# Two cross-attention loops: probabilities turned two units behind the scores instead of one

**Profile.** How to read it: one execution, slowest core, us unless ns; L and a number is a source line. 1 busy time by engine, 2 the same in 40 slices (tenths; PEclk the granted TensorE clock), 3 DMA queues, 4 the chain that set the end, 5 groups by cost and what they waited for, 6 DMA issues and landing times. The chain is left out here.

```text
span 3458.1 us, 43154 instructions
## 1 busy us (share of the span) xinstructions
PE 2302.2 (67%) x15033; PEld 1537.0 (44%) x15036; DVE 2228.4 (64%) x5522; ACT 1133.5 (33%) x2306; POOL 866.1 (25%) x665
## 2 busy tenths in 40 slices
PE   5577767765856996465746856777757465466657
PEld 3455555554635774122524633566743154111134
DVE  4999999997446554677385648333333554599941
ACT  3343434342322443322123633133321132333324
POOL 2212222221411000342001202222202130398900
PEclk8788889886867998657867978788868687698978
DMA  4111111110001441000002300000000000000000
GB/s 158 52 60 60 56 61 67 55 64 31 18 27 64 166 172 70 0 0 0 0 8 79 103 22 0 1 1 1 1 19 25 0 1 26 0 0 0 0 0 13
DMA packets 37552, 128.23 MB, mean 37 GB/s; under 512 B 4320, under 2 KB 6496, under 8 KB 31456
## 3 DMA queue, kind: packets, MB, share of 16 engines
q1 hardware_dynamic: 37344, 125.56, 9.7%
HBM read 78.35 MB, written 47.19 MB: 36 GB/s over the span
## 5 line engine op out<-in xcount | busy, mean ns | idle before, releaser
L2618 POOL TENSOR_TENSOR sub_drive<-sub_delta_u,xn_tok 128x512 f32<-128x512 f32 x192 | 359.1, 1897 | 128.5 <-ACT xn_tok L2599 98.4
L2587 PE MATMUL banks<-sub_state_out,ident 128*128 128x512 f32 x384 | 270.3, 797 | 161.4 <-DVE sub_state_out L2638 160.4
L912 DVE MATCH_REPLACE8 sub_topk_work<-sub_topk_best,sub_topk_work 128x256 f32<-128x256 f32 x896 | 356.7, 410 | 0.0
L2628 DVE TENSOR_TENSOR_SCAN sub_state<-sub_decay,sub_drive 128x512 f32<-128x512 f32 x192 | 327.2, 1706 | 45.4 <-ACT sub_decay L2607 45.4
L905 DVE MAX8 sub_topk_best<-sub_topk_work 128x8 f32<-128x256 f32 x896 | 312.9, 412 | 0.0
L958 POOL TENSOR_TENSOR sub_probs<-sub_probs,sub_topk_work 128x1024 f32<-128x1024 f32 x32 | 75.5, 2359 | 583.4 <-ACT sub_topk_work L533 583.4
L2587 PEld LDWEIGHTS banks<-sub_state_out,ident 128*128 128x128 f32 x384 | 72.6, 230 | 333.3 <-DVE sub_state_out L2638 331.9
L173 PE MATMUL banks<-xn_feat,weights 128*128 128x512 f32 x320 | 155.6, 649 | 47.7 <-PEq L79 35.4
L410 PE MATMUL banks<-fold,sub_own_out 128*128 128x64 f32 x128 | 32.4, 365 | 223.5 <-DVE sub_own_out L583 223.5
L791 PE MATMUL banks<-ctx_feat,weights 128*128 128x256 f32 x512 | 149.6, 446 | 12.1 <-ACT weights L832 12.1
L2607 ACT ACTIVATE sub_decay<-sub_delta,sub_neg_a 128x504 f32 x192 | 130.0, 712 | 68.8 <-DVE sub_state L2628 68.8
(11 more groups left out here) (518 smaller groups left out, 5490.7 us busy)
## 6 DMA issues: line engine op xcount, KB each, us to landing
kv<-weights SPq DMA_DIRECT2D x144, 256.0 KB, 2.0
sub_kv_pairs<-kv SPq DMA_DIRECT2D x32, 1024.0 KB, 7.0
kv<-weights SPq DMA_DIRECT2D x16, 512.0 KB, 2.6
sub_kv_pairs<-kv SPq DMA_DIRECT2D x16, 512.0 KB, 3.6
ctx_feat<-in_ctxT SPq DMA_DIRECT2D x1, 4096.0 KB, 16.1
sub_kv_pairs<-kv SPq DMA_DIRECT2D x16, 256.0 KB, 3.9
weights<-in_w SPq DMA_DIRECT2D x1, 3771.0 KB, 11.8
weights<-in_w SPq DMA_DIRECT2D x1, 3263.0 KB, 10.6
```

The costliest lines, as they stand in the source:

```text
L912: step(nc.vector.match_replace(work[:, g % 2, i, :], best[:, i, :], src[:, i, :], NEG))
L2587: nc.tensor.matmul(k.banks[:, c, :], k.ident[:, :], part[:, i % NP, :], start=(n == 0), stop=(n == STATES - 1)).then_inc(k.sem("parts_used ...
L2618: nc.gpsimd.tensor_tensor(drive[:, i % ND, :], du[:, c, cols], brow[:, n % (AHEAD + 1), :], ALU.mult).then_inc(k.sem("drive_ready"), 1)
L2628: nc.vector.tensor_tensor_scan(state[:, i % NS, :], decay[:, i % NB, :], drive[:, i % ND, :], 0.0, ALU.mult, ALU.add).then_inc(k.sem("scan ...
```

**Old kernel.**

- time, median of 3 runs: 3453.41 us (3452.53 to 3456.43)
- profiled execution: time, span: 3459.9 us, 3458.1 us
- whole span, busy: PE, DVE, ACT: 2302.2, 2228.4, 1133.5 us
- sublayer 4, 1135 to 1330 us: PE, DVE, ACT busy: 176.22, 111.55, 86.11 us of 195
- the same stretch: granted TensorE clock, DMA share: 1.00, 0.41
- sublayer 7, 1874 to 2005 us: PE, DVE, ACT busy: 109.70, 78.29, 77.11 us of 131
- the same stretch: granted TensorE clock, DMA share: 0.94, 0.26

**Computes.**

```python
# sublayer 4 (L1_xattn): 16 heads of 64; sublayer 7 (L2_xattn): 16 heads of 16
q = heads(layernorm(x) @ Wq)              # per sequence b: 64 queries
k, v = heads(ctx @ Wk), heads(ctx @ Wv)   # per sequence b: 256 keys
p = softmax(q @ k.T * scale)              # per head: 64 x 256
x = x + gate * ((p @ v) @ Wo + bo)        # gate = tanh(g) in sublayer 4, 1 in sublayer 7
```

**Patch.** In both loops the transposes take unit s-2 instead of s-1, and the value products unit s-3 instead of s-2; `probs` has three buffers instead of two; the output product comes one step later; ScalarE copies the turned probabilities of unit s-2 ahead of the exponentials of unit s, where it copied those of unit s-1 behind them. The loops get one more step at their end. The loads of keys and values and their waits are not edited. The edit is the same in both sublayers; sublayer 7 is shown.

```diff
-        probs = k.sb(ctx, "probs", [P, 2, 4, CTX])
+        probs = k.sb(ctx, "probs", [P, 3, 4, CTX])
...
-            return (s - 6) // 4 if s >= 6 and (s - 6) % 4 == 0 else None
+            return (s - 7) // 4 if s >= 7 and (s - 7) % 4 == 0 else None
...
             # TensorE
-                for s in range(n + 5):
+                for s in range(n + 6):
...
-                    g = s - 1
+                    g = s - 2
                     if 0 <= g < n:
                         pe.wait_ge(k.sem("exp_ready"), g + 1)
...
-                                ... probs[:, g % 2, i, part * P:(part + 1) * P],
+                                ... probs[:, g % 3, i, part * P:(part + 1) * P],
...
-                    g = s - 2
+                    g = s - 3
                     if 0 <= g < n:
                         b, fc = groups[g]
                         pe.wait_ge(k.sem("probsT_ready"), g + 1)
...
             # ScalarE
-                for s in range(n + 1):
-                    if s < n:
-                        act.wait_ge(k.sem("rowmax_ready"), s + 1)
-                        if s >= 2:
-                            act.wait_ge(k.sem("probs_turned"), s - 1)
-                        for i in range(4):
-                            last = nc.scalar.activation(probs[:, s % 2, i, :], ...)
-                        last.then_inc(k.sem("exp_ready"), 1)
-                    g = s - 1
+                for s in range(n + 2):
+                    g = s - 2
                     if 0 <= g < n:
                         act.wait_ge(k.sem("probs_turned"), g + 1)
                         if g >= 2:
                             act.wait_ge(k.sem("out_ready"), g - 1)
                         nc.scalar.copy(probsT[:, g % 2, :, :], ...).then_inc(k.sem("probsT_ready"), 1)
+                    if s < n:
+                        act.wait_ge(k.sem("rowmax_ready"), s + 1)
+                        if s >= 3:
+                            act.wait_ge(k.sem("probs_turned"), s - 2)
+                        for i in range(4):
+                            last = nc.scalar.activation(probs[:, s % 3, i, :], ...)
+                        last.then_inc(k.sem("exp_ready"), 1)
...
             # VectorE
-                for s in range(n + 5):
+                for s in range(n + 6):
...
-                    g = s - 2
+                    g = s - 3
```

More of the change, by code:

```diff
@@ L1105, in _ @@
                             for i in range(4):
-                                last = nc.tensor.transpose(k.banks[:, 4 + part, i * P:(i + 1) * P], probs[:, g % 2, i, part * P:(part + 1) * P],
+                                last = nc.tensor.transpose(k.banks[:, 4 + part, i * P:(i + 1) * P], probs[:, g % 3, i, part * P:(part + 1) * P],
                                                            k.ident[:, :])
                         last.then_inc(k.sem("probs_turned"), 1)
-                    g = s - 2
+                    g = s - 3
                     if 0 <= g < n:
@@ L1128, in _ @@
             def _(act):
-                for s in range(n + 1):
-                    if s < n:
-                        act.wait_ge(k.sem("rowmax_ready"), s + 1)
-                        if s >= 2:
-                            act.wait_ge(k.sem("probs_turned"), s - 1)
-                        for i in range(4):
-                            last = nc.scalar.activation(probs[:, s % 2, i, :], score(s)[:, i, :], ACT.Exp, bias=rowmax[:, s, i:i + 1], scale=scale)
-                        last.then_inc(k.sem("exp_ready"), 1)
-                    g = s - 1
+                for s in range(n + 2):
+                    g = s - 2
                     if 0 <= g < n:
@@ L1142, in _ @@
                         nc.scalar.copy(probsT[:, g % 2, :, :], k.banks[:, 4:6, :]).then_inc(k.sem("probsT_ready"), 1)
+                    if s < n:
[3 more added lines that the diff above has]
+                        for i in range(4):
+                            last = nc.scalar.activation(probs[:, s % 3, i, :], score(s)[:, i, :], ACT.Exp, bias=rowmax[:, s, i:i + 1], scale=scale)
+                        last.then_inc(k.sem("exp_ready"), 1)
             @block.vector
@@ L1763, in _ @@
                         nc.scalar.copy(probsT[:, g % 2, :, :], k.banks[:, 4:6, :]).then_inc(k.sem("probsT_ready"), 1)
+                    if s < n:
+                        act.wait_ge(k.sem("rowmax_ready"), s + 1)
+                        if s >= 3:
+                            act.wait_ge(k.sem("probs_turned"), s - 2)
+                        for i in range(4):
+                            last = nc.scalar.activation(probs[:, s % 3, i, :], score(s)[:, i, :], ACT.Exp, bias=rowmax[:, s, i:i + 1], scale=scale)
+                        last.then_inc(k.sem("exp_ready"), 1)
+                        if queries_at(s):
+                            queries_out(*queries_at(s))
             @block.vector
```

**Outcome.** Change in run time: +0.49%.

| | before | after |
|---|---|---|
| time, median (lowest to highest) of 11 runs | 3452.53 us (3446.27 to 3456.43) | 3470.8 us (3459.19 to 3475.76) |
| ratio after / before, 95% interval | | 1.0049 [1.0035, 1.0062] |
| profiled execution: time, span | 3459.9, 3458.1 us | 3467.34, 3465.5 us |
| sublayer 4, first scores to last residual add | 207.2 us | 225.5 us |
| sublayer 7, the same | 140.3 us | 134.0 us |

The kernel became slower by about 17 us (0.49%). The two loops of the profiled executions give +18.3 and -6.3 us, together +12.0. Their spans differ by only 7.4 us, mainly because the profile after happens to reach sublayer 4 earlier by 6.4 us (1124.9 instead of 1131.3 us); in the six profiles of this study that moment lies between 1118.1 and 1131.3 us, in code that no edit touches.

A forecast was written before the change was run, and what follows sets the result against it. Only loop steps of two cross-attentions count: TensorE nearly full in sublayer 4, waiting in sublayer 7, then late keys. Loss 11 less gain 7 is 4 us slower, 3457 us; range 3440 to 3470 us.

The forecast's parts named there:

- net forecast of +4 us: Whole kernel: sublayer 4 loses about 11 us, sublayer 7 gains 7; 4 us slower, 3457 us, no change within 0.2%.
- The mechanism: Both loops: keys queued behind later-waiting values get one step, not two; steps grow to 7.7 us (sublayer 4), 4.4 (sublayer 7).
- the size in sublayer 4: Sublayer 4: seven query steps each wait 1.85 us for keys, 13 us; 2 us saved; net loss about 11 us.
- All that there is to save: Sublayer 4: TensorE is nearly full already, so there is little to remove, 2 us in all by estimate.
- the sum: Sublayer 7: a pair of steps takes 7.55 us instead of 8.0, 0.45 x 15, a gain of only 7 us.
- slower end: Loads at their longest, 8.1 and 4.7 us: sublayer 4 loses some 19 us, sublayer 7 gains near nothing; 3472 us; slower 0.35.
- no change: Whole kernel: time stays within 0.2% of before; chance 0.43.
- other remark: Sublayer 7: removing a 1.69 us transpose wait in some 15 pairs gives about 25 us if key waits are milder; faster 0.22.

**Why the net forecast of +4 us became +17.**

**The main cause.** The key loads come too late, by the order of issue. SyncE issues the keys of sequence b+1 behind the values of sequence b, and those wait for a value product that the change puts one step later, so one step of TensorE instead of two is left to the keys. At the seven long waits of sublayer 4 the scores started 0.09 us after their keys had landed. The change with the keys issued ahead, and no other edit, took 3432.42 us: all waits for keys were gone, the 17 us of loss became a gain of 20 (ratio 0.9943). The same reordering without the change did almost nothing (0.9989). The gain is all in sublayer 7, 22.4 us; the loop of sublayer 4 took 210.0 us even then, against 207.2 before, so turning two units behind gave nothing there.

**The mechanism was foreseen, in both loops.** The prediction worked out that a step of sublayer 4 with query products would grow from 5.84 to 7.7 us, seven times, that the steps with the longer output product would hide the load, and that a step of sublayer 7 would grow from 3.16 to 4.4 us. Measured: seven waits in sublayer 4 and only one, of 0.13 us, at its output products; 4.3 to 5.2 us for such steps of sublayer 7 once the loop had settled.

**The step that failed is the size in sublayer 4.** The forecast was seven waits of 1.85 us, 13 us, less 2 us saved: a net loss of 11. The profile after showed +18.3 us, and the change in sublayer 4 alone cost 21 us by its ratio. These terms were off:

- The waits were 1.7 to 3.1 us each, 16.4 in all. The median transfer time was right (7.3 us against 7.2), but three of the seven keys that the scores waited for took 8.0 to 8.3 us to land. The last wait was 3.06 us, since the late steps of the loop have no query products to hide behind: they take 4.4 us, not 5.84. The forecast had used one step length for all seven.
- TensorE's clock was left out. In three of the seven steps behind a wait the mean granted clock was about 0.70, and the step took 5.6 us instead of 4.01: 3 x 1.56 = 4.7 us. With the change in sublayer 4 alone there were five such steps. The Trainium skill, "TensorE: Matmul & The Clock Gate", section "HAM oscillation — how this bites in real kernels", describes this for a kernel with longer waits for transfers and short stretches of matmuls between them: the clock falls in the wait, and the next stretch starts slow. The trace agrees, with its 0.70, but only for some of the waits: one of 1.79 us was followed by a slow step, one of 2.77 us was not.
- All that there is to save was put at 2 us, by estimate. The first four steps did save 3.2 us (13.41 instead of 16.66), but the end of the loop gave about 2 us back, as two value products now wait 1.38 us each for VectorE's normalization with no other work between them. In between about 1.5 us were saved: at the full clock the step behind a wait took 4.01 us and not 4.44 as before, since the normalization, which its value products waited 0.36 us for, was done by then, while the query steps became a little longer. Added up, 16.4 + 4.7 - 3.2 + 2 - 1.5 = 18.4 us, against the 18.3 of the profiles.

**In sublayer 7 the sum came out near, partly by luck.** The forecast was a gain of 0.45 us for each of 15 pairs of steps, 7 us. The change there alone gained 4 us by its ratio (0.7 to 7.6). The loop took 134.0 us instead of 140.3, but unedited, in the profile of the change in sublayer 4 alone, it took 136.7. And 13 pairs in the middle took 103.3 us instead of 103.6, so they gained nothing. In the first of them the keys landed 5.2 us after issue, and behind that wait, of 2.6 us, a step took 4.71 us instead of 3.12, at a mean granted clock of 0.64; the other twelve gained 0.24 us each. The gain came from the start of the loop (13.9 us instead of 17.8, where the kernel before also had a mean granted clock of 0.71) and from its end (16.9 instead of 18.9). In that other profile, unedited, they took 16.8 and 16.2, so only some 3 us at the start are sure. With the keys issued ahead the same 13 pairs take 86.6 us, 6.7 a pair, as the 3.12 us of work in a step and 0.9 for each output product would have it.

**The faster and the slower end.** The prediction put its slower end at 3472 us, by loads at their longest; the median of 3470.8 us is near it, just past the top of its range of 3440 to 3470. That is luck in part: the median load was hardly slower than forecast, and 4.7 us of the loss are TensorE's clock. The outcome is the one to which it gave 0.35, slower by more than 0.2%, and not its likeliest, no change. Its other remark was that without waits for keys 25 us are to be had in sublayer 7, from a wait of 1.69 us in every second step. That was read from one step: in the middle of the loop before, seven of the thirteen such steps waited 1.69 us and the six with the output product 0.63, and all waits of the transposes for ScalarE's copy came to 19.7 us. With the waits for keys gone the loop took 117.9 us, 22.4 less than before, so the size was nearly right.

**Transfers.** The Trainium skill, "DMA: Bandwidth & Descriptors", section "Anatomy of one DMA — SWDGE (gpsimd) path", gives a fit of 2.0 us and bytes / 436e3 for a transfer; by it, as an estimate, 2 MB of values and keys behind one another, taken as one transfer, need 6.8 us. The fit is given for loads of another issuing engine than SyncE. The trace agrees roughly: the second transfer landed 0.36 + 7.3 = 7.7 us after the first was issued. Some 2 us of the keys' 7.2 are due to the values ahead of them: in the kernel before with the keys issued ahead, where no load of the same step precedes them, they landed in sublayer 4 after 5.0 us (4.8 to 5.2).

**What to carry to other kernels.**

A deeper software pipeline moves every event that a load waits for; recount, for each buffer, how many steps lie between the release and the next use, and compare that with the time to landing. On a queue that issues in order, one load with a late wait holds back all loads behind it, so order them by when their waits are met. A short wait of TensorE can cost more than itself: look at the granted clock of the step behind it.

**What was not expected of the hardware.**

TensorE's clock did not fall after every wait of like length. After waits of 1.79, 2.73 and 3.06 us in sublayer 4 the next step ran at a mean granted clock of 0.69 to 0.70; after 1.73, 1.89, 2.48 and 2.77 us it ran at 1.00. With the change in sublayer 4 alone the next step was slow after 1.94, 2.59, 2.62, 2.87 and 3.12 us (0.55 to 0.71), and at 1.00 after 1.56 and 1.68. So the longer waits were more often followed by a slow step, but length alone does not decide it. What does was not tried. Such steps make a loop less steady, as 225.5 and 230.8 us show; the whole time does not show it clearly, as the runs after the change spread over 16.6 us, and those of the kernel before over 10.2 and, in twenty later runs, 15.1.
